# Self attention's causal mask added by VectorE together with the maximum, two pairs of heads in a step

**Profiler page.** How to read it: one execution, slowest core, us unless ns; L and a number is a source line. 1 busy time by engine, 2 the same in 40 slices (tenths; PEclk the granted TensorE clock), 3 DMA queues, 4 the chain that set the end, 5 groups by cost and what they waited for, 6 DMA issues and landing times.

```text
span 483.4 us, 10475 instructions
## 1 busy us (share of the span) xinstructions
PE 443.5 (92%) x3410; PEld 348.1 (72%) x3411; DVE 333.2 (69%) x932; ACT 281.6 (58%) x840; POOL 92.0 (19%) x98
## 2 busy tenths in 40 slices
PE   5879999999999898799989989988987999999991
PEld 5447878787877666577877877866735888888870
DVE  3957877777777555888658748928486776777750
ACT  3147776776776564687547738716316666666640
POOL 3822111111111000000000000000012445445532
PEclk9999999999999999999999999999979999999996
DMA  8960000000000008960000000000301232332321
GB/s 305 419 263 3 1 1 3 1 1 1 1 3 1 1 1 327 426 293 1 2 22 2 1 22 1 1 22 2 108 2 34 41 55 48 51 57 44 51 36 22
DMA packets 10296, 32.37 MB, mean 67 GB/s; under 512 B 1392, under 2 KB 6896, under 8 KB 8576
## 3 DMA queue, kind: packets, MB, share of 16 engines
q1 hardware_dynamic: 6416, 26.59, 13.8%
q0 software_dynamic: 3840, 5.25, 6.7%
HBM read 26.85 MB, written 4.98 MB: 66 GB/s over the span
## 4 chain that ended last, share of the span: by engine, by line
PE 79%; DVE 7%; ACT 6%; DMA 3%; issue 2%; POOL 0%; ACTq 0%; SPq 0%; DVEq 0%; POOLq 0%
PE bank L639 10%; PE bank L329 9%; PE bank L659 6%; PE bank L346 6%; PE bank L511 6%; PE bank L521 6%; PE bank L500 6%; PE bank L488 5%; PE bank L479 5%; PE bank L374 2%; PE bank L315 2%; ACT cp L1173 2%; PE bank L316 2%; PE bank L648 2%; DMA out<-y_sb,put_row 2%
## 5 line engine op out<-in xcount | busy, mean ns | idle before, releaser
L1173 ACT ACTIVATE cp<-bank,s_neg 128x256 f32<-128x256 f32 x128 | 60.3, 495 | 23.4 <-DVE s_neg L841 21.1
L1004 DVE TENSOR_TENSOR w_part<-moe_w,w_part 128x1024 fp32r<-128x1024 f32 x40 | 48.8, 1221 | 26.3 <-ACT w_part L1243 25.5
L639 PE MATMUL bank<-w_part,xgT 128*128 128x512 f32 x240 | 60.2, 399 | 0.9 <-DVE xgT L1018 0.9
L1115 ACT ACTIVATE cp<-bank,s_neg 128x128 f32<-128x128 f32 (+1 forms) x128 | 52.1, 423 | 2.7 <-DVE s_neg L794 2.3
L639 PEld LDWEIGHTS bank<-w_part,xgT 128*128 128x128 f32 x240 | 43.6, 188 | 9.7 <-DVE xgT L1018 1.2
L1243 ACT CAST w_part<-moe_w 128x1024 fp32r x40 | 41.6, 1042 | 12.7 <-issue 10.6
L841 DVE TENSOR_REDUCE s_neg<-bank 128x2 f32<-128x512 f32 x64 | 41.0, 684 | 9.9 <-PE bank L488 9.4
L1327 POOL TENSOR_TENSOR q_sb<-q_sb,work 128x256 f32<-128x256 f32 x32 | 23.2, 726 | 106.8 <-DVE work L773 106.8
L1370 POOL DMA_INDIRECT out<-y_sb,put_row x20 | 31.7, 1585 | 39.0 <-DVE y_sb L1025 31.1
L659 PE MATMUL bank<-moe_w,hT 128*128 x160 | 37.9, 380 | 0.8 <-ACT hT L1261 0.8
L861 DVE TENSOR_SCALAR cp<-cp,s_inv 128x256 f32<-128x256 f32 x128 | 36.5, 350 | 1.1
(11 more groups left out here) (191 smaller groups left out, 950.6 us busy)
## 6 DMA issues: line engine op xcount, KB each, us to landing
moe_w<-in_moe SPq DMA_DIRECT2D x8, 1536.0 KB, 16.7
wq<-in_wq SPq DMA_DIRECT2D x1, 2048.0 KB, 15.7
woT<-in_woT SPq DMA_DIRECT2D x1, 2048.0 KB, 20.9
x_sb<-in_x SPq DMA_DIRECT2D x1, 1024.0 KB, 4.9
cp<-in_wq_rot SPq DMA_DIRECT2D x1, 1024.0 KB, 8.9
wkcq_a<-in_wkcq_a SPq DMA_DIRECT2D x1, 1024.0 KB, 11.1
out<-x_sb SPq DMA_DIRECT2D x4, 256.0 KB, 2.2
xn_dram<-xn SPq DMA_DIRECT2D x4, 256.0 KB, 2.9
```

Of the source, the lines that this page charges most:

```text
L639: mm = nc.tensor.matmul(bank[5 * j + i][:, :], xgT[:, px, k, :], w_part[:, j, pw, cols], start=k == n == 0, stop=k == KC - 1 and n == 2)
L1004: nc.vector.tensor_tensor(w_part[:, j, 1, cols], moe_w[:, bass.ds(e, 1), cols].rearrange("p a n -> p (a n)"), w_part[:, j, 0, cols].bitcas ...
L1115: mm = nc.scalar.activation(p_sb[:, p % 4, i, blk], bank[2 * (p % 2) + i][:, blk], ACT.Exp, bias=s_neg[:, p, k:k + 1], accum_out=s_sum[:, ...
L1173: mm = nc.scalar.activation(cp[:, pair % 4, i, q * N:(q + 1) * N], bank[2 * (pair % 2) + i][:, q * N:(q + 1) * N], ACT.Exp, bias=s_neg[:, ...
```

**Old kernel.**

- time, median of 3 (lowest to highest): 484.59 us (484.21 to 485.46)
- profiled execution: 485.19 us, its span 483.4 us
- granted TensorE clock, mean over the span: 0.985 of full
- TensorE products busy: 443.5 us (92%)
- TensorE weight loads busy: 348.1 us (72%)
- VectorE busy: 333.2 us (69%)
- ScalarE busy: 281.6 us (58%)
- GpSimd busy: 92.0 us (19%)
- chain that ended last: TensorE 79%, VectorE 7%, ScalarE 6%, DMA 3%

**Task.**

```python
def _L0_attn_ref(x, Wqa, Wqb, Wkva, Wkvb, Wo):
    q = x @ Wqa @ Wqb                                # 16 heads of 16 + 64
    q = q.reshape(b, n, h, Q_HEAD_DIM)
    q_nope, q_pe = (q[..., :NOPE_DIM], q[..., NOPE_DIM:])
    ckv = x @ Wkva
    compressed_kv, k_pe = (ckv[..., :KV_LORA], ckv[..., KV_LORA:])
    ...
    q_pe = rope(q_pe)
    k_pe = rope(k_pe)
    ...
    scores = jnp.einsum('bnhd,bmhd->bhnm', qf, kf) * scale
    mask = jnp.tril(jnp.ones((n, n), dtype=bool))
    scores = jnp.where(mask[None, None], scores, jnp.finfo(scores.dtype).min)
    probs = jax.nn.softmax(scores, axis=-1)
    out = jnp.einsum('bhnm,bmhd->bnhd', probs, vf)
    ...
    return out @ Wo

x = x + _L0_attn_ref(_layernorm(x), ...)             # self attention
x = x + _L0_xattn_ref(_layernorm(x), ctx_512, ...)   # cross attention, 16 heads
x = x + _L0_ffn_ref(_layernorm(x), ...)              # 8 experts, the best 2 of each token
```

**Patch.** The mask products go. `maxima` on VectorE reads the scores from the bank, adds a float32 mask from a table of constants, multiplies by -1, writes the result to the tile of probabilities and keeps the minimum of each row, all in one instruction; ScalarE's exponential then reads and writes that tile with scale -1. The loops run over steps of two pairs. The rotary queries alternate between banks 6 and 7; the absorbed queries of two pairs share bank 0; the turned probabilities use banks 4 and 5 by head; the values of four pairs are multiplied together, in bank 7. VectorE's loop over the batches is written out. Behind the last pair the folds are interleaved anew with what is left of self attention, and the router's logits lie in two banks by four and four tiles in place of six and two.

```diff
-C_ALL = C_SPARE + 1
+C_MASK = C_SPARE + 1
+C_ALL = C_MASK + 2 * P
...
-        mask_bias = cb[:, B_MASK:B_MASK + P]
...
-            def queries(pair, col, n):
-
-                need(pe, s["q_rot_mul"], n)
-                for i in range(3):
-                    if i == 2:
-                        need(pe, s["q_abs"], n)
-                    dst = bank[6][:, i * N:(i + 1) * N] if i < 2 else bank[7][:, 0:N]
+            def rotary_queries(n):
+
+                pair, col = n % HP, n // HP * N
+                need(pe, s["q_rot_mul"], n - 1)
+                for i in range(2):
+                    dst = bank[6 + n % 2][:, i * N:(i + 1) * N]
                     w = qw[:, i * HP + pair, :]
                     nc.tensor.matmul(dst, w, qa_hi[:, col:col + N], start=True, stop=False)
                     mm = nc.tensor.matmul(dst, w, qa_lo[:, col:col + N], start=False, stop=True)
                 mm.then_inc(s["q_mm"], 1)
 
+            def absorbed_queries(g):
+
+                need(pe, s["s_max"], 4 * g - 3)
+                for j in range(2):
+                    pair, col = (2 * g + j) % HP, g // 4 * N
+                    dst = bank[0][:, j * N:(j + 1) * N]
+                    w = qw[:, 2 * HP + pair, :]
+                    nc.tensor.matmul(dst, w, qa_hi[:, col:col + N], start=True, stop=False)
+                    mm = nc.tensor.matmul(dst, w, qa_lo[:, col:col + N], start=False, stop=True)
+                mm.then_inc(s["q_abs_mm"], 1)
+
             def scores(b, p):
-                g = HP * b + p
-                need(pe, s["q_abs"], g + 1)
-                need(pe, s["q_rot_add"], g + 1)
-                need(pe, s["s_exp"], 2 * g - 2)
+                n = HP * b + p
+                need(pe, s["q_abs"], n // 2 + 1)
+                need(pe, s["s_max"], 2 * n - 2)
                 sides = [(i, slice(64 * i, 64 * i + 64)) for i in range(2)]
+                keys_of = lambda q: slice(b * N, b * N + (q + 1) * P)
+                blocks = lambda q: slice(q * P, q * P + (q + 1) * P)
                 for q in range(2):
-                    n = (q + 1) * P
-                    for part, keys in ((HP, k_abs), (0, k_rot)):
-                        for i, rows in sides:
-                            nc.tensor.matmul(bank[2 * (p % 2) + i][:, q * P:q * P + n], q_sb[rows, part + p, q * P:(q + 1) * P],
-                                             keys[rows, b * N:b * N + n], start=part == HP, stop=False,
-                                             tile_position=(64 * i, 0))
-                    for own in (True, False):
-                        for i, rows in sides:
-                            eye, mask = (B_IDENT, B_MASK) if own else (B_HALVES, B_HALVES + P)
-                            mm = nc.tensor.matmul(bank[2 * (p % 2) + i][:, 2 * q * P:(2 * q + 1) * P], cb[rows, eye:eye + P],
-                                                  cb[rows, mask:mask + P], start=False, stop=not own,
-                                                  tile_position=(64 * i, 0))
-                            if q == 1 and not own:
-                                mm.then_inc(s["s_mm"], 1)
-
-            def turn(b, p, i):
-                g = HP * b + p
-                need(pe, s["s_norm"], 2 * g - 4 + i + 1)
-                need(pe, s["p_out"], 2 * g - 4 + i)
-                for c in range(3):
-                    mm = nc.tensor.transpose(bank[4][:, c * P:(c + 1) * P],
-                                             p_sb[:, (p - 2) % 4, i, c * P:(c + 1) * P], ident)
-                mm.then_inc(s["p_mm"], 1)
-
-            def self_step(b, p, issue):
-                g = HP * b + p
-                if lagged(b, p, issue, 2):
-                    turn(b, p, 0)
-                if issue:
-                    scores(b, p)
-                if lagged(b, p, issue, 2):
-                    turn(b, p, 1)
-                if issue and g + 2 < B * HP:
-                    queries((p + 2) % HP, b * N if p < 6 else b * N + N, g + 2)
-                if p % 2 == 0 and lagged(b, p, issue, 3):
-                    pair = (p - 3) % HP
-                    heads = [(pair - 1 + k, i) for k in range(2) for i in range(2)]
-                    need(pe, s["p_out"], 2 * g - 4)
-                    if pair % 4 == 1:
-
-                        need(pe, s["o_out"], 2 * b - (p == 0))
-                    if p == 4:
-                        need(pe, s["x2_out"], b)
+                    for i, rows in sides:
+                        nc.tensor.matmul(bank[2 * (p % 2) + i][:, blocks(q)], q_sb[rows, HP + p, q * P:(q + 1) * P],
+                                         k_abs[rows, keys_of(q)], start=q == 0, stop=False, tile_position=(64 * i, 0))
+                need(pe, s["q_rot_add"], n + 1)
+                for q in range(2):
+                    for i, rows in sides:
+                        mm = nc.tensor.matmul(bank[2 * (p % 2) + i][:, blocks(q)], q_sb[rows, p, q * P:(q + 1) * P],
+                                              k_rot[rows, keys_of(q)], start=False, stop=q == 1, tile_position=(64 * i, 0))
+                        if q == 1:
+                            mm.then_inc(s["s_mm"], 1)
+
+            def turn(n):
+                for i in range(2):
+                    need(pe, s["s_norm"], 2 * n + i + 1)
+                    need(pe, s["p_out"], 2 * n - 1 + i)
+                    for c in range(3):
+                        mm = nc.tensor.transpose(bank[4 + i][:, c * P:(c + 1) * P], p_sb[:, n % 4, i, c * P:(c + 1) * P], ident)
+                    mm.then_inc(s["p_mm"], 1)
+
+            def values(b, quad):
+
+                need(pe, s["p_out"], 2 * (HP * b + 4 * quad + 4))
+                for first in (4 * quad, 4 * quad + 2):
                     for c in range(2):
-                        for n, i in heads:
+                        for n, i in [(first + k, i) for k in range(2) for i in range(2)]:
                             j = 32 * (2 * (n % 2) + i)
                             v = (2 * n + i) * VP
                             cols = slice(0, N) if c == 0 else slice(N, N + P)
-                            mm = nc.tensor.matmul(bank[5][j:j + VP, c * P:N], v_all[:, 2 * (b - (p < 3)) + c, v:v + VP],
+                            mm = nc.tensor.matmul(bank[7][j:j + VP, c * P:N], v_all[:, 2 * b + c, v:v + VP],
                                                   pT[n % 4][:, i, cols],
-                                                  start=pair % 4 == 1 and c == 0, stop=pair % 4 == 3 and c == 1,
+                                                  start=first % 4 == 0 and c == 0, stop=first % 4 == 2 and c == 1,
                                                   tile_position=(0, j))
-                            if c == 1:
+                            if first % 4 == 2 and c == 1:
                                 mm.then_inc(s["pv_mm"], 1)
-                if p == 3 and b > 0:
-
-                    pe.wait_ge(s["o_out"], 2 * b)
-                    for q in range(2):
-                        for grp in range(2):
-                            mm = nc.tensor.matmul(bank[5][:, q * D:(q + 1) * D], oT[:, grp, q * P:(q + 1) * P],
-                                                  wo[:, grp, :], start=grp == 0, stop=grp == 1)
-                    mm.then_inc(s["wo_mm"], 1)
+
+            def project(b, dst):
+
+                pe.wait_ge(s["o_out"], 2 * b + 2)
+                for q in range(2):
+                    for grp in range(2):
+                        mm = nc.tensor.matmul(dst[:, q * D:(q + 1) * D], oT[:, grp, q * P:(q + 1) * P],
+                                              wo[:, grp, :], start=grp == 0, stop=grp == 1)
+                mm.then_inc(s["wo_mm"], 1)
+
+            def self_step(b, u):
+                g = 4 * b + u
+                more = g + 1 < 4 * B
+                scores(b, 2 * u)
+                scores(b, 2 * u + 1)
+                if u == 1 and b > 0:
+                    values(b - 1, 1)
+                if u == 2 and b > 0:
+                    project(b - 1, bank[7])
+                if u == 3:
+                    values(b, 0)
+                if more:
+                    rotary_queries(2 * g + 2)
+                    absorbed_queries(g + 1)
+                if g >= 1:
+                    turn(2 * g - 2)
+                if more:
+                    if u == 1:
+                        need(pe, s["o_out"], 2 * b)
+                    if u == 2:
+                        need(pe, s["x2_out"], b)
+                    if u == 3:
+                        need(pe, s["o_out"], 2 * b + 1)
+                    rotary_queries(2 * g + 3)
+                if g >= 1:
+                    turn(2 * g - 1)
 
             pe.wait_ge(s["v_out"], NT)
             pe.wait_ge(s["qw_lo"], 1)
             pe.wait_ge(s["qa_lo"], 2)
-            queries(0, 0, 0)
-            queries(1, 0, 1)
+            rotary_queries(0)
+            absorbed_queries(0)
+            rotary_queries(1)
             pe.wait_ge(s["wo_in"], 16)
             for b in range(B):
```

(213 more changed lines are left out.)

20 lines of the change are left out of this document (11 added, 9 removed).

**Effect.** The edit saved 3.0% of the run time.

The changed kernel takes 470.12 us (median, 469.56 to 473.5) against 485.02 us (484.21 to 485.67) of the kernel before on the same chip: ratio 0.970, 95% interval 0.967 to 0.973, faster by 14.9 us. The profiled execution's span is 467.7 us, 15.7 us less than before.

What follows compares the result with a forecast made beforehand. The prediction took TensorE to bound self attention: 484.6 us less 10 for the mask products and 3 for waits, plus 1 lost at folds and logits, gave 472.6 us. It forecast 473 us, range 464 to 481.

Steps and rivals of the forecast that it cites:

- TensorE bounds the attention stage: Self attention, 32 pairs of heads: TensorE never rests, about 4 us a pair, against VectorE's 3.1 and ScalarE's 2.7 us.
- The mask products hold TensorE for 0.31 us a pair, 10 us, all of it on the path: Self attention: products adding the mask hold TensorE 0.11 + 0.20 us a pair; removing them gains 10 us over 32 pairs.
- Freed banks and double banks bring 3 us of waits ahead of TensorE's products: Self attention: earlier-freed score banks, alternating banks for turned probabilities and rotary queries save 0.1 us a pair, 3 us in all.
- Folds and the router lose 1 us at most: End of self attention with the folds, and logits split in 4 and 4 tiles: 1 us lost at most.
- The fused maximum costs as much as the plain one: VectorE's maximum with mask added and scores written: same price as the plain 416 ns over 256 columns.
- the feared read: Slower side (chance of slower 0.07): separate accumulator reads, some 0.3 us each, four a pair; VectorE 4.3 us, kernel near 490.
- the up to 0.1 us put as a risk: VectorE's fused maximum: up to 0.1 us each for its accumulator, as a risk beside the equal price.
- ScalarE reads the same amount from another place, at no cost: ScalarE in self attention: reads the same amount from another place; no loss was entered in the sum.
- The fixed cost that was to be saved: ScalarE in self attention: one fixed cost saved for each two pairs, with no time given.
- VectorE gets 85 to 95 per cent busy and begins to limit: Self attention at 3.6 us a pair: VectorE would be 85 to 95 per cent busy and begin to limit.

**Why the prediction was right, and where it was not.**

The forecast was 473 us (464 to 481); the changed kernel takes 470.1 us. The direction and the size hold. The terms were 10 and 3 us gained in attention and 1 us lost at the ends; measured were 11.4 us in attention and 3.5 us gained at the ends, so that part of the nearness is luck, and one of the terms had a wrong reason.

- **TensorE bounds the attention stage.** Right: the chain of waits over 50 to 150 us of the kernel before holds nothing but TensorE's lines.
- **The mask products hold TensorE for 0.31 us a pair, 10 us, all of it on the path.** This step was mis-sized, and its reason was too short. In the old order of single pairs, with the mask on VectorE and the sums of the exponentials left out, TensorE has no waits, as in the kernel before; there the absence of the products shortens the stage by 8.1 us, and the score products take 0.07 us a pair more. In the new order of two pairs the stage is 9.1 us longer with the products than without any mask. But with the mask moved to VectorE alone, in the old order, the kernel takes 482.8 us: 2.6 us. TensorE's time was on the path only as long as other rings were shorter. With the products gone, every other pair ended in a ring through ScalarE of 3.53 us: copy of a second head, four exponentials, the scaling of a query, copy of the next first head, and only then the next turn into the same bank. Shortening ScalarE's queue there, by leaving out the sums of the exponentials, gave 5.2 us; the same edit in the changed kernel gave 0.4 us.
- **Freed banks and double banks bring 3 us of waits ahead of TensorE's products.** The number was near, by luck, and the reason was wrong: the kernel before had no such waits, as TensorE was busy for all of the 64.65 us of 16 pairs. The new order with the mask products left in, its score banks freed after the exponential as before, is 3.4 us shorter in the stage because a pair takes 3.90 us of TensorE instead of 4.04, of which 0.03 are waits: turns 0.05 us less, values and projection 0.05, mask products 0.06, scores 0.02, queries 0.04 more. And the prediction had no term for what the two parts do together. They bring 2.7 us (mask to VectorE) and 3.4 us (order) alone in the stage, and 11.35 us together. Of the 5.2 us that belong to neither, 4.0 are ScalarE's ring, which cost 5.3 us of the stage in the old order and 1.3 in the new one (by leaving out the sums in each), and 1.2 are TensorE's own work, of which the order saves 4.6 us without the products and 3.4 with them.
- **Folds and the router lose 1 us at most.** Wrong in sign. The folds are 2.4 us shorter: before, the last turns took bank 4 one after the other, with waits of 0.72 and 0.71 us for ScalarE's copies. All five kernels of the old order take 26.6 us there, the new order with the mask products 24.2. The stretch from the first logit to the first mask count is 1.15 us shorter: with four and four tiles the second group's first products (from 333.91 us) run while ScalarE still copies the last rows (334.11 to 334.70), where TensorE had waited 0.77 us. This stretch varies, and in each of the eleven traces TensorE's granted clock falls from 1.00 to 0.50 somewhere in it: 7.2 to 8.0 us in the five kernels of the old order, 6.3 to 7.1 us in the six of the new one. Neither was run by itself.
- **The fused maximum costs as much as the plain one.** Right: 418 ns against 416, and its accumulator read (81 ns) delays the next maximum by 0.01 us. Without any mask the changed order takes 470.4 us, the same time. The 0.3 us of the feared read, and the up to 0.1 us put as a risk, were the author's estimates; no run shows them, the read took 81 ns.
- **ScalarE reads the same amount from another place, at no cost.** Not quite: the exponentials start 44 and 43 ns further apart from the tile than from the bank, 0.17 us a pair in ScalarE's queue. The fixed cost that was to be saved is there: one scaling of 512 columns took 583 ns, where before two of 256 columns took 397 ns each, 0.21 us less for each two pairs. In the changed kernel, mask on VectorE and all, the stage is 1.2 us longer than in the same order without a mask; in the old order, which ScalarE held, 2.1 us.
- **VectorE gets 85 to 95 per cent busy and begins to limit.** Right in size: 88.06 us of 100 between 50 and 150 us, and VectorE's lines stand in the chain there. That the stage is 1.2 us shorter with no mask and 1.3 us shorter with ScalarE's sums left out says that no single engine sets it now.

The main cause, outright: the products leave TensorE, and an order of two pairs keeps ScalarE from eating the saving and shortens TensorE's own work. Moving the mask alone brings 2.6 us, the order alone 6.7 us (with folds and router), both 14.9 us. Of the 11.4 us in the stage, 8.1 us are the products (old order, TensorE without waits), 4.6 us more the order's saving of TensorE's work, and 1.3 us are given back to ScalarE's queue; the other 3.5 us are folds and router.

Which pieces of the order do it is known in part. The schedule needs two banks for the turned probabilities and the maxima ahead of the divisions: each undone by itself in the changed kernel costs far more than the whole gain, 55 us and 37 us, of which by an estimate from the granted clock (0.90 and 0.94 over the stage) at most 16 and 9 us go to the stretches at 0.50. What each of them gives is not shown by that; the swap of maxima and divisions by itself in the old order costs 8.3 us. The earlier release of the score banks is not needed for the gain: without it and without a mask the new order's stage takes 114.6 us against the changed kernel's 115.8. The second bank for the rotary queries, the absorbed queries of two pairs in one bank, the values of four pairs at once and VectorE's written-out loop were not varied alone, so how the order's gain splits among them stays open.

**What to carry to other kernels.**

Before a saving on the bounding engine is booked in full, follow the second ring: for each other engine, add up what stands in its queue between two uses of the same buffer, and book only the gap between that sum and the present pace (here TensorE was spared 0.25 us a pair, and 0.08 us came back). Where the bounding engine has no waits, a change of order can't save any; look then at the spacing of its own instructions (here the order took 2.19 us out of 16 pairs that way). Where a buffer is emptied by an engine with long work in its queue, a second buffer and the place of the copy in that queue are one decision (here the one bank cost 55 us). Changes of order come as a set: test the whole set with the cost put back, not each swap alone.

**What the runs showed of the hardware.**

VectorE's divisions ran slower where they met GpSimd's addition. In the changed kernel they alternate, 1.01 us for the four of a pair, and 1.50 us when GpSimd has just begun (15 of the 128 divisions meet it, and took 772 ns where the others of 128 columns took 281):

```profile
100.84 1.01 DVE L806 TENSOR_SCALAR cp<-cp,s_inv 128x128 f32<-128x128 f32 x4
...
103.71 0.73 POOL L1387 TENSOR_TENSOR q_sb<-q_sb,work 128x256 f32<-128x256 f32 x1 [4.90 <-DVE work L796]
103.74 1.50 DVE L806 TENSOR_SCALAR cp<-cp,s_inv 128x128 f32<-128x128 f32 x4
```

All 128 divisions take VectorE 39.6 us, where they took 32.3 us before. The fused maxima kept their time under the same addition: the 32 of 128 that met it took 283 ns for 128 columns and 419 ns for 256, the other 96 284 and 417 ns. One of them:

```profile
125.35 0.74 POOL L1387 TENSOR_TENSOR q_sb<-q_sb,work 128x256 f32<-128x256 f32 x1 [3.41 <-DVE work L796]
...
125.39 0.42 DVE L817 CUSTOM_DVE_ANT_0 cp<-bank,cf 128x256 f32<-128x256 f32 x1
```

Why the one slowed and the other did not, no run shows, and what these 7 us of VectorE are worth in time was not measured.

ScalarE's exponential with its sum took longer from the tile in SBUF than from a bank of PSUM. In the changed kernel its instructions take 401 ns for 128 columns and 498 ns for 256, from a bank in the same order without a mask 381 and 486 ns. By their starts the difference is larger: 396 and 492 ns from one exponential to the next, against 353 and 449. From the bank, in the kernel before, and from the tile, in the changed kernel:

```profile
161.61 0.46 ACT L1115 ACTIVATE cp<-bank,s_neg 128x256 f32<-128x256 f32 x1
...
162.05 0.36 ACT L1115 ACTIVATE cp<-bank,s_neg 128x128 f32<-128x128 f32 x1
...
162.40 0.48 ACT L1115 ACTIVATE cp<-bank,s_neg 128x256 f32<-128x256 f32 x1
```

```profile
104.54 0.41 ACT L1148 ACTIVATE cp<-cp,s_neg 128x128 f32<-128x128 f32 x1
...
104.93 0.51 ACT L1148 ACTIVATE cp<-cp,s_neg 128x256 f32<-128x256 f32 x1
...
105.42 0.86 ACT L1156 COPY cpT<-bank 128x384 f32<-128x384 f32 x2
```

TensorE's granted clock was 1.00 of full through the attention stage in nine of the eleven traces. In the two where TensorE waited most, with one bank for both heads' turns (idle 17.9 of the 85.4 us of 16 pairs) and with the divisions ahead of the maxima (12.5 of 75.3 us), it fell to 0.50 for parts of it, 31.8 of 165.7 us and 17.1 of 149.0 us.
